# A four-stage embedding kernel on one core: the squared-scale product moved from GpSimd to VectorE, a pair's rows sent together, the token stage reordered

## The chip, the cores and the metric

The kernel runs on one core of one Trainium2 chip. The metric is the device time of one execution in microseconds. Three runs of the kernel before gave 1086.74 us (median), 1082.37 us and 1087.61 us.

## What is computed

The input is 32 images (3 x 96 x 96) and 32 texts of 77 ids. Each image is normalised, mixed over its channels, cut into 36 patches and projected to 192 columns; each id picks a row of a table. So there are 32 pieces of 113 tokens by 192. Four blocks follow, each with a residual: linear attention, a gated feed-forward with one expert of three per piece, an inner-step attention, and a feed-forward with four experts of sixteen per token.

```python
xn = (x - mu) * jax.lax.rsqrt(var + EPS) * ln_w + ln_b
xc = jnp.einsum('bchw,oc->bohw', xn, w) + conv_b[None, :, None, None]
tokens = jnp.einsum('bld,ed->ble', patches, proj_w) + proj_b      # + pos_emb

# the inner step, per head of 16 columns (12 heads)
Z1 = XK @ W1c + b1c
x_hat = (Z1 - mu) / std
grad_out = (gamma * x_hat + beta) - (XV - XK)
g = grad_out * gamma
z = (D * g - jnp.sum(g, -1) - x_hat * jnp.sum(g * x_hat, -1)) / (D * std)
W1n = W1c - XK.T @ (z * eta / m)
out = XQ + ln_fwd(XQ @ W1n + b1n, gamma, beta)
```

With `grad_out * gamma` written out, `x_hat` is multiplied by gamma squared. That product is what the text calls the squared-scale product.

## The kernel before

The kernel is written engine by engine, with semaphores set by hand. Each engine's program is a list that it works off in order; an instruction that waits holds up all that stands behind it on that engine. Pieces are worked on two at a time, so there are 16 pairs, and each stage runs over the pairs with the steps of several pairs interleaved.

Token stage. The images lie in `X`. VectorE takes statistics of each (`patch_stats`), works out the inverse root for 16 images at once (`patch_root`, lines 1539 to 1560), and multiplies by the weight of the normalisation (`patch_scale`). ScalarE subtracts and scales (`patch_normalise`, line 590). TensorE projects three images at a time, a group (`patches`, line 968), with the weights `convT`. ScalarE makes nine products for them (line 574) and three products must be summed for each of the channels: the second and third are in `parts`, and GpSimd adds them to `convT` (line 477). TensorE also makes a bias row from `lnwb` with `convT` and from the convolution's bias with `projT` (`patch_bias`, lines 956 and 959), which VectorE needs for each `patch_add` (line 1583). SyncE copies the result of `patch_add` into `h`, one DMA per image (line 394). GpSimd gathers the text rows into `h`, one indirect DMA per piece (line 465), eight of them ahead of the two sums and 24 behind them.

VectorE then takes statistics of whole pieces in lots (`first_stats`, line 1611, and small steps up to line 1599). `LOTS` gives their bounds: (0, 8), (8, 14), (14, 24), (24, 32). The first lot runs ahead of the attention stage, the others in its pairs 1, 5 and 8. ScalarE may normalise a pair (`att_normalise`, line 603) only once the lot of its first piece is done. Groups 0 to 4 of the images are projected ahead of the attention stage, the later ones inside it, one per pair from pair 3 on; ScalarE normalises group 5 right behind `att_normalise(3)` in its pair 1.

Inner step. In round t VectorE makes `xh` (`ttt_hat`, line 1920) and other steps of earlier pairs, lines 1936 to 1998. GpSimd multiplies `xh` by `gam2` into `t1` (`ttt_gamma`, line 495). VectorE adds `dl` to get `gg` (line 1944), then the product with `xh`, a sum by head and a product with the rate (lines 1948 to 1953). GpSimd makes `xs` (`ttt_along`, line 502), and VectorE subtracts (`ttt_step`, line 1959). TensorE turns that into a gradient (line 1250), sends the sum through `ttt_project` (line 1288), and builds the new weights, with a copy on ScalarE (line 741). GpSimd also sends the rows of pair t - 3 to their experts, one indirect DMA for each of eight choices (`dispatch`, line 513): seven behind `xs` of round t, and the eighth between `t1` and `xs` of round t + 1.

Of the kernel before, what the change touches and what calls it, by code (L numbers as in the profile page):

```python
# [10 lines left out]
ALU = mybir.AluOpType  # L11
# [38 lines left out]
LOTS = ((0, 8), (8, 14), (14, 24), (24, 32))  # L50
# [26 lines left out]
def when(eng, sem, n):  # L77

    if not isinstance(n, int) or n > 0:
        eng.wait_ge(sem, n)  # L80
# [22 lines left out]
def patch_after(t):  # L103

    return t + AHEAD - 3 if 3 <= t and t + AHEAD - 3 < PATCHES else None
# [64 lines left out]
def build(nc, x_d, ids_d, lnwb_d, convb_d, projT_d, projb_d, pos_d, table_d, att_d, attp_d, gate0_d,  # L170
# [3 lines left out]
    with ctx:  # L174
# [288 lines left out]
        def _(pool):  # L463
# [7 lines left out]
            for b in range(B // 4):  # L471
                gather(b)


            pool.wait_ge(S["tok_prod"], 1)
            for o in (1, 2):
                nc.gpsimd.tensor_tensor(convT[:, :, :, :], convT[:, :, :, :], parts[:, o - 1], ALU.add)\
                    .then_inc(S["tok_bias0"], 1)
                pool.wait_ge(S["tok_bias0"], o)
            for b in range(B // 4, B):  # L480
                gather(b)
# [8 lines left out]

            def ttt_gamma(t):

                pool.wait_ge(S["ttt_xh"], t + 1)
                when(pool, S["ttt_g"], t)
                G.tensor_tensor(t1[:, :], xh[:, :], gam2[:, :, :].rearrange("p i c -> p (i c)"), ALU.mult)\  # L495
                 .then_inc(S["ttt_t1"], 1)
# [22 lines left out]
            for t in range(STEPS):  # L519
                if t < PAIRS:  # L520
                    ttt_gamma(t)
                if 0 <= t - 4 < PAIRS:
                    dispatch(t - 4, 7, 8)
                if t < PAIRS:
                    ttt_along(t)
                if 0 <= t - 3 < PAIRS:
                    dispatch(t - 3, 0, 7)
# [41 lines left out]
        def _(act):  # L569
# [69 lines left out]
            att_normalise(0)  # L639
            att_normalise(1)  # L640
            att_xT(0)
# [64 lines left out]
            def ttt_normalise(t):  # L706
                act.wait_ge(S["ln_ready"], 7 + 2 * t // HALF)
                when(act, S["ttt_xT"], t - 1)
                normalise(t, t % 2, S["ttt_xn"])
# [126 lines left out]
            act.wait_ge(S["ln_ready"], 7)  # L836
# [101 lines left out]
        def _(pe):  # L938
# [13 lines left out]
            def patch_bias():  # L952
                pe.wait_ge(S["tok_w"], 1)
                pe.wait_ge(S["tok_bias0"], 2)
                for k in range(CHUNKS):
                    pe.matmul(wide[0][0:ROWS, 0, 0:C], xgb[:, 1, k, :], convT[:, k // 2, k % 2, :],
                              start=(k == 0), stop=False)
                for k in range(CHUNKS):
                    ins = pe.matmul(wide[0][0:ROWS, 0, 0:C], xgb[:, 0, k, :], projT[:, k // 2, k % 2, :],
                                    start=False, stop=(k == CHUNKS - 1))  # L960
                ins.then_inc(S["tok_bias_mm"], 1)
# [97 lines left out]
            def gate0_mean(half):  # L1059

                c = slice(half * HALF, (half + 1) * HALF)
                pe.wait_ge(S["ln_ready"], 5 + half)
# [423 lines left out]
        def _(dve):  # L1486
# [127 lines left out]

            patch_stats(0, HALF)
            patch_root(0)
            patch_scale(0)
# [4 lines left out]
            patch_stats(HALF, 22)  # L1622
            patch_add(1)
            patch_scale(3)
            patch_stats(22, 27)
            patch_add(2)
            patch_scale(4)
            patch_stats(27, B)
            patch_add(3)
            first_stats(0)  # L1630
            patch_add(4)

# [99 lines left out]
            for t in range(PAIRS):  # L1732
# [3 lines left out]
                att_keys(t, slot)  # L1736
                if patch_after(t + 1):
                    patch_scale(patch_after(t + 1))
# [8 lines left out]
                if t == 1:  # L1747
                    first_stats(1)
                if t == 5:
                    first_stats(2)  # L1750
                if t == 8:
                    first_stats(3)
# [188 lines left out]
            def ttt_inner(t):  # L1941

                dve.wait_ge(S["ttt_t1"], t + 1)
# [445 lines left out]
```

## Time and profile before

| | before |
|---|---|
| median of three runs | 1086.74 us |
| profiled execution | 1086.47 us |
| its span | 1084.6 us |
| TensorE matmul busy | 934.0 us (86%) |
| VectorE busy | 634.7 us (59%) |
| ScalarE busy | 399.9 us (37%) |
| GpSimd busy | 393.8 us (36%) |

The span runs from the first instruction to the last; some 2 us lie around it. A busy share is an average over stages that have different limits. The stages can be told apart in the timeline: tokens up to about 47 us, the linear attention up to 210, the first feed-forward up to 406, the inner step up to 678, the sixteen experts up to 1027, the final sums to the end. The granted clock is the share of TensorE's full clock that it was given; it has two levels, 1.00 (2.4 GHz) and 0.50 (1.2 GHz), and a stretch can show a mean of both.

### The profile page before, as it was taken

The page shows a single profiled execution, that of the slowest core. Times are in us where ns is not written, and L with a number is a line of the kernel's source. Part 1 is how long each engine was busy: PE and PEld are TensorE (multiplying, and loading weights), DVE is VectorE, ACT ScalarE, POOL GpSimd, SP SyncE. Part 2 cuts the span into 40 slices and gives each one's busy share as a digit, 9 for nine tenths or more (in the row PEclk, how much of TensorE's full clock was granted, in tenths as well). Part 3 has the DMA queues.
Part 4 walks back from the last instruction along what each step waited for, and adds up shares of the span by engine and source line. Part 5 has one row for each costly group of instructions (what it writes and reads, how often), then busy time and mean ns, then how long its engine had stood idle before and what let it go on. Part 6 is the DMA issues. An engine that isn't in the chain of part 4 may idle for free.

```text
span 1084.6 us, 19920 instructions
## 1 busy us (share of the span) xinstructions
PE 934.0 (86%) x4896; PEld 706.9 (65%) x4897; DVE 634.7 (59%) x2281; ACT 399.9 (37%) x984; POOL 393.8 (36%) x442
## 2 busy tenths in 40 slices
PE   2689999899999998998998987999999999999600
PEld 1568787687677776777777766666666666666400
DVE  7565564624433336778789777665555555555456
ACT  4233322223222334556566543353333333333200
POOL 6700000000000001166566566656666566665500
PEclk9899999989999999998798785799999999999855
DMA  8200199999999309211111121332222222222297
GB/s 268 62 6 7 26 275 241 238 233 232 226 231 231 69 1 218 69 53 49 49 52 49 49 65 62 92 85 77 73 80 73 77 77 77 77 77 72 74 283 208
DMA packets 110320, 123.68 MB, mean 114 GB/s; under 512 B 11773, under 2 KB 100649, under 8 KB 109675
## 3 DMA queue, kind: packets, MB, share of 16 engines
q1 hardware_dynamic: 92526, 92.88, 36.6%
q0 software_dynamic: 13824, 27.21, 7.7%
q10 hardware_dynamic: 3904, 2.78, 1.0%
q8 instruction: 33, 0.54, 0.2%
q14 instruction: 33, 0.27, 0.1%
HBM read 45.79 MB, written 76.15 MB: 112 GB/s over the span
## 4 chain that ended last, share of the span: by engine, by line
PE 67%; DVE 14%; issue 7%; DMA 5%; POOL 3%; ACT 3%; ACTq 0%; DVEq 0%; SPq 0%; POOLq 0%
PE wide L1341 16%; PE bank L1360 8%; PE wide L1134 7%; PE bank L1152 6%; PE wide L1005 4%; DMA out<-inner 3%; PE bank L1350 3%; PE bank L1332 2%; PE wide L1288 2%; PE bank L1011 2%; PE bank L1143 2%; PE bank L1055 1%; PE wide L1266 1%; PE bank L1068 1%; PE wide L1224 1%
## 5 line engine op out<-in xcount | busy, mean ns | idle before, releaser
L1341 PE MATMUL wide<-early,inner 97*128 (+1 forms) x512 | 195.4, 505 | 5.3 <-issue 4.7
L495 POOL TENSOR_TENSOR inner<-inner 113x384 f32<-113x384 f32 x16 | 16.1, 1004 | 392.3 <-DVE inner L1920 392.1
L513 POOL DMA_INDIRECT slots<-rows,slot_s x128 | 126.9, 991 | 74.6 <-DVE slot_s L2026 39.8
L545 POOL DMA_INDIRECT ycomb<-inner,dest x116 | 116.7, 1006 | 51.7 <-issue 46.7
L1341 PEld LDWEIGHTS wide<-early,inner 97*128 97x128 f32 (+1 forms) x512 | 90.6, 193 | 53.3 <-issue 16.5
L1360 PE MATMUL bank<-early,inner 97*128 (+1 forms) x512 | 108.4, 333 | 0.7 <-DVE inner L2053 0.7
L798 ACT COPY inner<-bank 96x256 f32<-96x256 f32 x128 | 47.1, 368 | 148.0 <-PE bank L1332 147.9
L1134 PE MATMUL wide<-rows,xT 97*113 (+1 forms) x256 | 97.1, 503 | 1.8 <-issue 1.8
L2038 DVE COPY inner<-inner 128x1 f32<-128x1 f32 x116 | 17.9, 154 | 128.5 <-PE wide L1341 97.3
L556 POOL TENSOR_TENSOR inner<-inner 128x192 f32<-128x192 f32 x116 | 67.4, 581 | 66.2 <-ACT inner L805 35.2
L1360 PEld LDWEIGHTS bank<-early,inner 97*128 97x128 f32 (+1 forms) x512 | 80.9, 191 | 5.3 <-issue 1.8
L1152 PE MATMUL bank<-rows,early 128*113 x384 | 69.6, 332 | 7.7 <-DVE early L1821 7.7
L1152 PEld LDWEIGHTS bank<-rows,early 128*113 128x113 f32 x384 | 63.7, 181 | 18.9 <-issue 18.7
L1812 DVE SCALAR_TENSOR_TENSOR h<-bank,gone,h 113x192 f32<-113x192 f32 x32 | 13.4, 418 | 81.4 <-PE bank L1152 81.4
L805 ACT ACTIVATE inner<-inner 128x192 f32<-128x192 f32 x116 | 42.1, 363 | 51.1 <-DVE inner L2041 51.0
L1332 PEld LDWEIGHTS bank<-ident,inner 128*96 128x96 f32 x256 | 32.9, 129 | 42.7 <-issue 26.2
L1134 PEld LDWEIGHTS wide<-rows,xT 97*113 97x113 f32 (+1 forms) x256 | 42.3, 183 | 23.9 <-issue 6.0
L1350 PE MATMUL bank<-ident,inner 128*96 128x128 f32 x256 | 50.7, 280 | 4.3 <-POOL inner L556 2.8
L1224 PE MATMUL wide<-inner,xT 96*113 96x384 f32 (+1 forms) x128 | 50.1, 537 | 0.0
L1332 PE MATMUL bank<-ident,inner 128*96 128x128 f32 x256 | 49.9, 276 | 0.0
L1005 PE MATMUL wide<-early,xT 96*113 96x384 f32 x128 | 49.4, 533 | 0.6 <-ACT xT L616 0.6
L2053 DVE TENSOR_SCALAR inner<-bank,inner 128x192 f32<-128x192 f32 x116 | 48.1, 415 | 3.0 <-PE bank L1360 2.9
(306 smaller groups left out, 1862.8 us busy)
## 6 DMA issues: line engine op xcount, KB each, us to landing
slots<-early SPq DMA_DIRECT2D x116, 388.0 KB, 9.1
inner<-slots SPq DMA_DIRECT2D x128, 97.0 KB
inner<-ycomb SPq DMA_DIRECT2D x16, 672.0 KB
early<-in_m SPq DMA_DIRECT2D x1, 4608.0 KB
rows<-in_x SPq DMA_DIRECT2D x4, 864.0 KB, 7.5
rows<-in_f SPq DMA_DIRECT2D x2, 1728.0 KB
out<-inner ACTq DMA_DIRECT2D x16, 168.0 KB
early<-in_m SPq DMA_DIRECT2D x1, 2304.0 KB
```

Of the source, the lines that this page charges most:

```text
L513: G.indirect_dma_start(out=slots_d, out_offset=bass.IndirectOffsetOnAxis(ap=slot_s[:, t, k:k + 1], axis=0), in_=rowbuf[:, slot, k, :], in_ ...
L545: G.indirect_dma_start(out=ycomb_d, out_offset=bass.IndirectOffsetOnAxis(ap=dest[:, slot, :], axis=0), in_=ys[:, slot % 2, :], in_offset=N ...
L556: G.tensor_tensor(ac[:, slot % 2, :], pr[:, slot % 2, :], sg[:, slot % 2, :], ALU.mult)\
L1005: ins = pe.matmul(wide[0][0:N, i, 0:2 * C], xT[0:HC, slot, k, i, :], watt[0:HC, k, C:3 * C], start=(k == 0), stop=(k == 1))
L1134: ins = pe.matmul(wide[i][0:N, n, 0:384], xT[0:rows, slot, k, i, :], w1[0:rows, bass.ds(e, 1), k, 384 * n:384 * n + 384], start=(k == 0), ...
L1152: ins = pe.matmul(bank[3][0:N, i * 256:i * 256 + C], hT[:, i, k, :], w2[:, bass.ds(e, 1), k, :], start=(k == 0), stop=(k == FT - 1))
L1224: ins = pe.matmul(wide[0][0:N, i, 0:2 * C], xT[0:rows, t % 2, k, i, :], wtok[0:rows, k, 0:2 * C], start=(k == 0), stop=(k == 1))
L1332: ins = pe.transpose(bank[0][0:HC, k * 128:k * 128 + 128], xb[:, slot, k * HC:k * HC + HC], ident[:, :])
L1341: ins = pe.matmul(up[slot % 2][:, 0:2 * I1], xTm[0:nrow, slot % 2, k, :], m1[0:nrow, bass.ds(e, 1), k, :], start=(k == 0), stop=(k == 1))
L1350: ins = pe.transpose(bank[1][0:HC, k * 128:k * 128 + 128], ac[:, slot % 2, k * HC:k * HC + HC], ident[:, :])
L1360: ins = pe.matmul(bank[3][:, 0:C], aT[0:nrow, slot % 2, k, :], m2[0:nrow, bass.ds(e, 1), k, :], start=(k == 0), stop=(k == 1))
L2053: V.tensor_scalar(ys[:, slot % 2, :], bank[3][:, 0:C], weight[:, slot, :], None, ALU.mult)\
```

## The change

- `LOTS` has five lots: (0, 2), (2, 6), (6, 14), (14, 24), (24, 32). The first is taken ahead of group 2's `patch_add`, the second behind that of group 4, the third in pair 1, the fourth in pair 5 and the fifth in pair 8.
- The two sums into `convT` are made by VectorE (`patch_weights`), behind `patch_root(0)`. GpSimd sends its 32 gathers in one row.
- In `patch_bias` the product with `projT` comes first and the one with `convT` waits for those sums.
- The statistics of the second half of the images are split otherwise; the last four are taken in pair 0 of the attention stage, behind `att_keys`.
- ScalarE's `att_xT(0)` stands ahead of `att_normalise(1)`.
- In the inner step VectorE makes `t1` itself, at the head of `ttt_inner`; GpSimd's `ttt_gamma` is gone, and all eight DMAs of pair t - 3 follow `xs` of round t.

```diff
-LOTS = ((0, 8), (8, 14), (14, 24), (24, 32))
+LOTS = ((0, 2), (2, 6), (6, 14), (14, 24), (24, 32))
@@ GpSimd
-            for b in range(B // 4):
-                gather(b)
-            pool.wait_ge(S["tok_prod"], 1)
-            for o in (1, 2):
-                nc.gpsimd.tensor_tensor(convT[:, :, :, :], convT[:, :, :, :], parts[:, o - 1], ALU.add)\
-                    .then_inc(S["tok_bias0"], 1)
-                pool.wait_ge(S["tok_bias0"], o)
-            for b in range(B // 4, B):
+            for b in range(B):
                 gather(b)
...
-            def ttt_gamma(t):
-                pool.wait_ge(S["ttt_xh"], t + 1)
-                when(pool, S["ttt_g"], t)
-                G.tensor_tensor(t1[:, :], xh[:, :], gam2[:, :, :].rearrange("p i c -> p (i c)"), ALU.mult)\
-                 .then_inc(S["ttt_t1"], 1)
...
                 if t < PAIRS:
-                    ttt_gamma(t)
-                if 0 <= t - 4 < PAIRS:
-                    dispatch(t - 4, 7, 8)
-                if t < PAIRS:
                     ttt_along(t)
                 if 0 <= t - 3 < PAIRS:
-                    dispatch(t - 3, 0, 7)
+                    dispatch(t - 3, 0, 8)
@@ ScalarE
             att_normalise(0)
+            att_xT(0)
             att_normalise(1)
-            att_xT(0)
...
-                act.wait_ge(S["ln_ready"], 7 + 2 * t // HALF)
+                act.wait_ge(S["ln_ready"], 8 + 2 * t // HALF)
@@ TensorE
                 pe.wait_ge(S["tok_w"], 1)
-                pe.wait_ge(S["tok_bias0"], 2)
                 for k in range(CHUNKS):
-                    pe.matmul(wide[0][0:ROWS, 0, 0:C], xgb[:, 1, k, :], convT[:, k // 2, k % 2, :],
+                    pe.matmul(wide[0][0:ROWS, 0, 0:C], xgb[:, 0, k, :], projT[:, k // 2, k % 2, :],
                               start=(k == 0), stop=False)
+                pe.wait_ge(S["tok_bias0"], 1)
                 for k in range(CHUNKS):
-                    ins = pe.matmul(wide[0][0:ROWS, 0, 0:C], xgb[:, 0, k, :], projT[:, k // 2, k % 2, :],
+                    ins = pe.matmul(wide[0][0:ROWS, 0, 0:C], xgb[:, 1, k, :], convT[:, k // 2, k % 2, :],
                                     start=False, stop=(k == CHUNKS - 1))
@@ VectorE
+            def patch_weights():
+                dve.wait_ge(S["tok_prod"], 1)
+                link(V.tensor_tensor(convT[:, :, :, :], convT[:, :, :, :], parts[:, 0], ALU.add))
+                V.tensor_tensor(convT[:, :, :, :], convT[:, :, :, :], parts[:, 1], ALU.add).then_inc(S["tok_bias0"], 1)
+
             patch_stats(0, HALF)
             patch_root(0)
+            patch_weights()
             patch_scale(0)
             patch_scale(1)
             patch_bias()
             patch_add(0)
             patch_scale(2)
-            patch_stats(HALF, 22)
+            patch_stats(HALF, 18)
             patch_add(1)
             patch_scale(3)
-            patch_stats(22, 27)
+            patch_stats(18, 20)
+            first_stats(0)
             patch_add(2)
             patch_scale(4)
-            patch_stats(27, B)
+            patch_stats(20, 24)
             patch_add(3)
-            first_stats(0)
+            patch_stats(24, 28)
             patch_add(4)
+            first_stats(1)
...
                 att_keys(t, slot)
+                if t == 0:
+                    patch_stats(28, B)
...
                 if t == 1:
-                    first_stats(1)
+                    first_stats(2)
                 if t == 5:
-                    first_stats(2)
+                    first_stats(3)
                 if t == 8:
-                    first_stats(3)
+                    first_stats(4)
...
             def ttt_inner(t):
+                dve.wait_ge(S["ttt_xh"], t + 1)
+                V.tensor_tensor(t1[:, :], xh[:, :], gam2[:, :, :].rearrange("p i c -> p (i c)"), ALU.mult)\
+                 .then_inc(S["ttt_t1"], 1)
                 dve.wait_ge(S["ttt_t1"], t + 1)
```

## Rows read from the trace of the kernel before

**Rows 1.** The page's chain of work that ended last, by engine

```profile
PE 67%; DVE 14%; issue 7%; DMA 5%; POOL 3%; ACT 3%; ACTq 0%; DVEq 0%; SPq 0%; POOLq 0%
```

**Rows 2.** Timeline of the token stage: start us, us, engine, line, operation [idle before <-releaser]

```profile
16.95 2.97 DVE L1505 SCALAR_TENSOR_TENSOR early<-early 128x16 f32<-128x16 f32 x1
...
17.25 5.35 POOL L477 TENSOR_TENSOR early<-early 128x1152 f32<-128x1152 f32 x2
...
17.56 1.76 ACT L581 ACTIVATE early<-ones,convb 128x108 f32<-128x108 f32 x6
...
20.16 2.47 DVE L1507 TENSOR_TENSOR early<-early 128x16 f32<-128x16 f32 x1
...
22.75 4.14 PE L956 MATMUL wide<-early 128*108 128x192 f32 x12 [6.68 <-POOL early L477]
...
23.14 0.17 DVE L1559 SCALAR_TENSOR_TENSOR early<-early 128x16 f32<-128x16 f32 x1
...
26.68 2.68 PE L959 MATMUL wide<-early 128*108 128x192 f32 x12
...
31.36 0.36 DVE L1583 TENSOR_TENSOR early<-bank,early 108x192 f32<-108x192 f32 x1 [1.20 <-PE bank L968]
...
36.81 0.33 DVE L1583 TENSOR_TENSOR early<-bank,early 108x192 f32<-108x192 f32 x1
...
41.19 2.17 DVE L1611 BATCH_NORM_STATS2 stats<-h 113x6 f32<-113x192 f32 x8 [1.48 <-DMA h<-early]
...
46.17 0.17 DVE L1599 SCALAR_TENSOR_TENSOR shift<-mean,rstd 113x8 f32<-113x8 f32 x1
...
47.56 0.96 PE L984 MATMUL bank<-ident,xn 113*96 113x113 f32 x4 [7.28 <-ACT xn L603]
...
49.14 5.46 PE L1005 MATMUL wide<-early,xT 96*113 96x384 f32 x8 [0.62 <-ACT xT L616]
...
58.82 2.81 PE L1005 MATMUL wide<-early,xT 96*113 96x384 f32 x8
```

**Rows 3.** Timeline of the attention stage, pairs 1 and 2, ScalarE and VectorE

```profile
68.22 0.98 ACT L603 ACTIVATE xn<-h,shift,rstd 113x192 f32<-113x192 f32 x2
69.11 1.47 ACT L590 ACTIVATE rows<-rows,early 128x216 f32<-128x216 f32 x3
...
72.31 0.17 DVE L1599 SCALAR_TENSOR_TENSOR shift<-mean,rstd 113x6 f32<-113x6 f32 x1
...
72.87 0.96 DVE L1573 TENSOR_TENSOR early<-rows,early 128x216 f32<-128x216 f32 x3
```

**Rows 4.** Timeline of one round of the inner step

```profile
553.74 1.48 DVE L1998 TENSOR_TENSOR rows<-inner 113x8 f32<-113x8 f32 x1
...
554.15 1.03 POOL L495 TENSOR_TENSOR inner<-inner 113x384 f32<-113x384 f32 x1
555.21 0.56 DVE L1944 TENSOR_TENSOR inner<-inner 113x384 f32<-113x384 f32 x1
```

**Rows 5.** VectorE's groups by line, 415 to 655 us: busy us, mean ns, idle before

```profile
L1944 DVE TENSOR_TENSOR inner<-inner 113x384 f32<-113x384 f32 x16 | 8.9, 555 | 5.5 <-POOL inner L495 5.5
...
L1936 DVE SCALAR_TENSOR_TENSOR inner<-inner 113x4 f32<-113x4 f32 x14 | 8.0, 568 | 0.0
...
L1998 DVE TENSOR_TENSOR rows<-inner 113x8 f32<-113x8 f32 x13 | 6.2, 475 | 0.4
```

**Rows 6.** Busy time by window: PE, PEld, DVE, ACT, POOL, granted clock, DMA share, GB/s

```profile
507.00:526.00 19.00, 17.69 (x65) 13.92 (x66) 12.75 (x51) 9.97 (x22) 10.52 (x11) 0.56 0.13 43
542.00:557.50 15.50, 14.92 (x98) 11.44 (x96) 14.29 (x52) 10.75 (x25) 10.39 (x11) 1.00 0.15 52
```

**Rows 7.** Timeline of GpSimd in the same round

```profile
545.49 1.00 POOL L513 DMA_INDIRECT slots<-rows,slot_s  x1 [2.50 <-DVE slot_s L2026]
546.80 0.97 POOL L513 DMA_INDIRECT slots<-rows,slot_s  x1 [0.30 <-issue]
...
557.26 1.07 POOL L502 TENSOR_TENSOR inner<-inner 113x384 f32<-113x384 f32 x1 [0.60 <-DVE inner L1951]
```

More of the change, by code:

```diff
@@ L835, in _ @@
             ins.then_inc(S["gate1_scaled"], 1)
-            act.wait_ge(S["ln_ready"], 7)
+            act.wait_ge(S["ln_ready"], 8)
             act.wait_ge(S["ffn_xT"], PAIRS)
@@ L1061, in gate0_mean @@
                 c = slice(half * HALF, (half + 1) * HALF)
-                pe.wait_ge(S["ln_ready"], 5 + half)
+                pe.wait_ge(S["ln_ready"], 6 + half)
                 pe.matmul(bank[0][0:HC, 0:2 * HALF].rearrange("p (k b) -> p k b", k=2), ones[0:N, 0:HC],
```

## The prediction

> **What bounds the kernel now.** I read first the page's chain of work that ended last: TensorE holds 67% of it and VectorE 14%, GpSimd 3% [rows 1]. So an edit pays only in a stretch where TensorE waits. Then I followed the chain in order of time and found two such stretches that the diff touches: the token stage, where the first attention matmul starts at 49.14 us and the second pair's at 58.82 us [rows 2], and the 16 rounds of the inner step, 415 to 655 us, where each round runs VectorE, TensorE, ScalarE, VectorE in a ring. The timeline of the token stage shows what fills it, the timeline of one round what VectorE does ahead of the sum `gg`, and the groups by line over all rounds how often. FFN, the expert blocks and the final sums have no edit; they should only move.
>
> **Token stage, the two sums into convT.** GpSimd makes them, 5.35 us for both [rows 2]. What is to be seen is beside them: a VectorE step of 128x16 elements takes 2.97 us and another 2.47 us, where the same kind is 0.17 us a few rows on (the last step of the root) [rows 2]. So the root of the variance is stretched by 5.1 us in all. Without the GpSimd sums it ends at 23.31 - 5.1 = 18.2 us. ScalarE is then itself the later one: it ends its work for the bias at 19.32, so the scaling of the images starts 4.0 us earlier than now. VectorE gains the two sums of 128x1152. No row has this size on VectorE; from below, the 0.55 us of 384 elements [rows 4] times three is 1.65 less fixed parts, say 1.2 us each; from above GpSimd's own 2.7 us each. I take 1.35 each, nearer to VectorE's own row, so they end at 20.9 us. They are waited for by TensorE only in the second half of the bias product, since the projT half now comes first and needs ScalarE alone. TensorE so starts at 19.35 and not at 22.75, and keeps its 4.14 + 2.68 us [rows 2]: bias done at 26.2 instead of 29.36, **3.2 us earlier**. With 2.7 us a sum the second half would wait for 0.2 us, no more. The 24 later gathers start 5.5 us earlier too, but they were not on the path.
>
> **Token stage, the smaller first lot.** Now the statistics of the first eight images wait for the rows of group 2: its sum starts at 36.81, the statistics begin at 41.19 when the rows have landed, that is 4.05 us after the sum's end, and end at 46.34 [rows 2]. In the new order the first lot has two images and needs group 0 alone. Its sum was at 31.36, now 28.2, so its rows land at 28.5 + 4.05 = 32.6 us. VectorE is by then through the other steps it is given first, about 32. Eight statistics take 2.17 us, so two take 0.55; the 2.95 us of small steps behind them stay [rows 2]. The first lot is ready at 36.1 us. The price is on VectorE's queue: the sum of group 2, the scaling of group 4 (0.97 us) and so its matmuls stand behind that lot. TensorE is through with group 4 at about 39.6 (40.3 now, from the idle time ahead of 47.56) and turns the first pair at once: first attention matmul at 40.7 instead of 49.14. If the clock is still high it takes 2.8 us as at 58.82 and not 5.46 as at 49.14 [rows 2], ending at 43.5. But VectorE now has the second lot (four images, 1.1 + 2.95 us) from 40.4 to 44.5, so the keys start at 44.5, one us late. From keys to the second pair's matmul it was 4.1 us; now four statistics of raw images lie in it (0.27 us for 192 elements makes 0.3 for 216, so 1.2 us), but the query no longer waits for a slow TensorE, and I get 3.7 us. The second pair's matmul starts at 48.2 instead of 58.82: **10.6 us earlier**.
>
> **What the lots give back.** This is the step that I would miss by looking at the first matmul alone. Pair 3 (images 6 and 7) was in the first lot, and its normalising on ScalarE ran at 68.22, with the scaling of patch group 5 right behind it at 69.11 (1.47 us). Now it belongs to the third lot, whose small steps end where those of the second lot do now, at 72.48, plus two more images (0.55): 73.0 [rows 3]. Normalising then ends at 74.0, the scaling of group 5 at 75.5, and VectorE, which took up that group at 72.87 [rows 3], waits until 75.5. The query, the sums and TensorE's matmuls of group 5 stand behind this on VectorE: **2.6 us given back**. I count it whole, since each step of this part of the attention is a ring of the same engines. Net for the token stage and attention: 10.6 - 2.6 = **8.0 us**.
>
> **Inner step.** Now GpSimd's product of `xh` and `gam2` takes 1.03 us at 554.15, and VectorE's 113x8 product at 553.74 lasts 1.48 us beside it; only then does `gg` start, at 555.21 [rows 4]. Unstalled that product is 0.17 us. Over the rounds the stall falls on one of three places. Line 1936 has 8.0 us for 14 where 0.15 each would be 2.1 (5.9 lost); line 1998 has 6.2 us for 13 where 0.17 each would be 2.2 (4.0 lost); line 1944 has 5.5 us of idle time for the GpSimd product itself [rows 5]. That is 15.4 us. The Trainium skill (SBUF — State Buffer, "Who interferes with whom") says that a VectorE instruction with two SBUF inputs and a GpSimd instruction that reads SBUF exclude each other for the whole instruction; by that all 15.4 us go, while by a port that is merely shared out some of the 1.48 us would stay. The row ends with GpSimd's instruction, which speaks for the first. In return VectorE gets one 113x384 product per round: 0.55 us of work, 0.59 from one start to the next dependent one, 16 x 0.59 = 9.4 us. Net 15.4 - 9.4 = **6.0 us**. In the few rounds at low clock VectorE waits for TensorE anyway; there the stall was 0.5 and the product is 0.6, so nothing is lost or won. In rounds with the stall in line 1936 the rows for ScalarE come 1.3 us earlier too, some tenths more. I take 6.2. Bounds: 3 us if half of the rounds turn out bound by ScalarE's copies and expert scaling, 9 if ScalarE's earlier rows count in each.
>
> **Eight rows in one go.** GpSimd has the same number of DMAs. Their starts are 1.31 us apart once and then 1.27 (0.97 and 0.30 idle) [rows 7]. From the first at 545.49 the eighth ends at 555.4. Behind it in the queue waits the product `xs`, which starts at 557.26 now and would be due at 556.5. Cover 1.1 us; in the two rounds where line 1944 now waits longest it is 0.2 us. I cost it at nothing; without cover a round pays what is late.
>
> **The sum.** The profiled run took 1086.47 us, its span is 1084.6, and the median of three is 1086.74, so it is a typical one. 1086.5 - 8.0 - 6.2 = 1072.3; I say **1072.5 us**.
>
> **Rivals.** (a) *The clock falls in the token stage.* Now TensorE is idle for 7.28 us up to 47.56 [rows 2] and the first attention matmuls run at half rate: 5.46 for 2.81 us. In the new order it still idles for about 3 us ahead of group 4 and works little until 40.7. If the clock falls there, 2.7 us go: 1075. The Trainium skill (TensorE: Matmul & The Clock Gate, Part 1) says that the state depends on recent activity and that its phase is not tied to the kernel's start, so that one kernel can show different counts of slow matmuls; by that this case could come and go between runs.
> (b) *Other rounds at low clock.* A round at a granted 0.56 takes 19.0 us, one at 1.00 takes 15.5 [rows 6]. A shorter round meets other moments. Two more such rounds cost 7 us: 1079.5. Two fewer: 1065.5.
> (c) *The slower side: the shorter round makes TensorE's pauses fall so that the clock is low in six more rounds.* 6 x 3.5 = 21 us against 14.2 won: 1093. It decides from the fourth such round (no change) on. For it speaks that two rounds of this kind exist now; against it, that pauses get shorter.
> (d) *GpSimd's burst is late.* Were its DMAs 1.6 us apart, `xs` would be about 1.6 us late in 12 rounds: 19 us, 1091. All rows show 1.3.
> (e) *The stall doesn't go* but only moves to the product `xs`, which GpSimd keeps: 9.4 us paid, nothing freed, 1086.5 - 8.0 + 9.4 = 1088. Against it: the long rows stand beside line 495 alone [rows 4].
>
> **Chances.** Forecast 0.48; (a) 0.20; (b) two more 0.13, two fewer 0.07; (c) 0.05; (d) 0.03; (e) 0.04. A measurement here tells about 0.5% (5.4 us) from no change, so faster means under 1081.3: forecast, (a), both of (b) but for a part: 0.84. Same 0.10, slower 0.06. The range for 8 in 10 runs from two low rounds fewer (1065) less a little to two more: 1064 to 1081.
>
> **What would show it.** Right: VectorE's lines 1505 and 1507 at 0.2 us in the first 20 us; first attention matmul near 41, second pair's near 48; a wait of VectorE for ScalarE's group 5 near 65; lines 1936 and 1998 at 0.15 and 0.17 us in every round; rounds at full clock near 15.0 instead of 15.5. Wrong: idle time of VectorE before line 1959 for GpSimd, more stretches at 0.5 of the clock between 415 and 655, or TensorE's group 4 later than 41 us.

## The result and the profile after

The changed kernel takes 1051.59 us (median of 4 runs, 1049.09 to 1057.2) where the kernel before, run beside it, takes 1084.55 us (1081.49 to 1087.61): a ratio of 0.9711, interval 0.967 to 0.9753. The profiled execution took 1053.41 us, its span is 1051.4 us, 33.2 us less than before. The forecast of 1072.5 us had the direction right and less than half of the size; the time lies 12 us below the range.

The page of the kernel after: busy time and share of each engine, then the chain that ended last, by engine (the line that answers to [rows 1]) and by line.

```profile
PE 911.7 (87%) x4896; PEld 687.1 (65%) x4897; DVE 632.6 (60%) x2315; ACT 399.7 (38%) x984; POOL 376.8 (36%) x424
...
PE 64%; DVE 12%; POOL 8%; issue 7%; DMA 6%; ACT 2%; SPq 0%; ACTq 0%; DVEq 0%; POOLq 0%
PE wide L1321 16%; PE bank L1340 8%; PE wide L1114 8%; POOL slots L497 7%; PE bank L1132 6%; DMA out<-inner 3%; PE wide L985 3%; PE bank L1330 3%; PE bank L1312 3%; PE bank L991 2%; PE bank L1123 2%; PE bank L948 2%; PE bank L1035 2%; PE bank L1048 1%; PE wide L1268 1%
```

Two things are new. TensorE's matmul busy time fell by 22.3 us (934.0 to 911.7), though it has no less work (4896 matmuls in both): it ran the same matmuls at a higher clock. And GpSimd's row DMAs (line 497, 513 before) now hold 7% of the chain, where GpSimd as a whole held 3% [rows 1].

**Token stage.** Timeline of the kernel after (columns as in [rows 2]). Lines 1485, 1487, 1539, 1563, 1591, 1579 and 985 are 1505, 1507, 1559, 1583, 1611, 1599 and 1005 before; 1598 and 1599 are the two new sums, 939 and 935 the two halves of the bias product.

```profile
16.90 0.17 DVE L1485 SCALAR_TENSOR_TENSOR early<-early 128x16 f32<-128x16 f32 x1
17.31 0.17 DVE L1487 TENSOR_TENSOR early<-early 128x16 f32<-128x16 f32 x1
...
17.68 1.76 ACT L561 ACTIVATE early<-ones,convb 128x108 f32<-128x108 f32 x6
...
17.94 0.17 DVE L1539 SCALAR_TENSOR_TENSOR early<-early 128x16 f32<-128x16 f32 x1
...
18.03 1.35 DVE L1598 TENSOR_TENSOR early<-early 128x1152 f32<-128x1152 f32 x1
...
19.42 1.36 DVE L1599 TENSOR_TENSOR early<-early 128x1152 f32<-128x1152 f32 x1
19.49 3.84 PE L935 MATMUL wide<-early 128*108 128x192 f32 x12 [3.46 <-ACT early L561]
...
23.17 2.11 PE L939 MATMUL wide<-early 128*108 128x192 f32 x12
...
31.57 0.62 DVE L1591 BATCH_NORM_STATS2 stats<-h 113x6 f32<-113x192 f32 x2 [0.53 <-DMA h<-early]
...
34.80 0.16 DVE L1579 SCALAR_TENSOR_TENSOR shift<-mean,rstd 113x2 f32<-113x2 f32 x1
...
41.05 2.83 PE L985 MATMUL wide<-early,xT 96*113 96x384 f32 x8 [0.62 <-ACT xT L596]
...
44.26 0.17 DVE L1579 SCALAR_TENSOR_TENSOR shift<-mean,rstd 113x4 f32<-113x4 f32 x1
...
48.09 2.17 PE L985 MATMUL wide<-early,xT 96*113 96x384 f32 x6
...
62.11 0.17 DVE L1579 SCALAR_TENSOR_TENSOR shift<-mean,rstd 113x8 f32<-113x8 f32 x1
62.32 0.99 ACT L583 ACTIVATE xn<-h,shift,rstd 113x192 f32<-113x192 f32 x2 [4.74 <-DVE shift L1579]
63.21 1.47 ACT L570 ACTIVATE rows<-rows,early 128x216 f32<-128x216 f32 x3
...
64.78 0.97 DVE L1553 TENSOR_TENSOR early<-rows,early 128x216 f32<-128x216 f32 x3 [2.03 <-ACT rows L570]
```

The two stretched steps of the root are 0.17 us each instead of 2.97 and 2.47 [rows 2], the sums take 1.35 and 1.36 us on VectorE and end at 20.78 us, before TensorE wants them. The first attention matmul is at 41.05 us (49.14 before), the second pair's at 48.09 (58.82). VectorE then waits 2.03 us for ScalarE's scaling of group 5, which stands behind the normalising of pair 3. The fourth pair's matmul is at 69.75 us where it was at 77.82: 8.1 us remain, and 8.0 at the first matmul of the feed-forward (203.8 against 211.8).

**Inner step.** Groups by line over the rounds of the kernel after (line, engine, operation, shapes, count, busy us, mean ns, idle time before). Lines 1927, 1992 and 1938 are 1936, 1998 and 1944 in [rows 5]; 1935 is the new product.

```profile
L1935 DVE TENSOR_TENSOR inner<-inner 113x384 f32<-113x384 f32 x16 | 9.2, 573 | 0.0
L1938 DVE TENSOR_TENSOR inner<-inner 113x384 f32<-113x384 f32 x16 | 9.0, 562 | 0.6
...
L1992 DVE TENSOR_TENSOR rows<-inner 113x8 f32<-113x8 f32 x13 | 2.3, 174 | 0.4
L1927 DVE SCALAR_TENSOR_TENSOR inner<-inner 113x4 f32<-113x4 f32 x14 | 2.1, 151 | 0.0
```

The stalls are gone: 151 ns instead of 568, 174 instead of 475, and 0.6 us of idle time ahead of the sum instead of 5.5. VectorE pays 9.2 us for them. So far this is the forecast. But the 16 rounds, from the first subtraction of VectorE (line 1953, 1959 before) to the last, took 211.3 us, 25.1 less and not 6. The windows of these stretches in the kernel before and after (window, its length, busy time and instructions of TensorE, its weight loads, VectorE, ScalarE and GpSimd, then the granted clock, DMA share, GB/s) show that TensorE's clock is part of it; first before:

```profile
419.68:656.11 236.43, 212.50 (x1216) 168.57 (x1214) 188.29 (x693) 132.87 (x295) 126.95 (x126) 0.88 0.22 63
```

and after:

```profile
410.80:622.10 211.30, 193.44 (x1221) 152.60 (x1219) 186.34 (x707) 133.18 (x295) 114.63 (x111) 0.97 0.25 71
```

The granted clock rose from 0.88 to 0.97: TensorE was at 0.50 for some 58 us of the first window and 12 us of the second. From subtraction to subtraction the rounds, in order, were (us):

```
before 12.7 14.8 13.9 15.4 15.8 15.3 19.1 16.3 15.3 15.9 15.3 19.1 16.2 15.4 15.8
after  12.8 14.5 13.7 14.0 13.9 13.9 14.0 14.6 14.1 14.1 14.2 15.5 13.9 13.9 13.9
```

Cut into three parts, the 15 periods say this. From the copy of the new weights (ScalarE, line 721, 741 before) to the next sum `gg`, VectorE's part: 7.0 us less in all. From the subtraction through TensorE's gradient, `ttt_project` and weights to that copy: 57.8 us instead of 70.5, 12.7 less. This part is 3.7 us now in all rounds but the first three and one of 5.2; before, it was 5.0 to 6.2 in eight of the 15: in six of them the clock fell in it, and in two TensorE was still behind from the low stretch just before. From `gg` to the subtraction: 3.2 us each now, but 6.0 in two of the rounds before (5.4 less). With the 8.9 us that the first round starts earlier (410.80 against 419.68) that is 34.0; the end comes 33.2 earlier, so 0.8 was given back behind the rounds.

The rows that show the difference are TensorE's gradient and `ttt_project` (line 1288) in two rounds before, the first with no wait for the subtraction, the second with one:

```profile
543.70 0.92 PE L1250 MATMUL bank<-inner 113*96 113x97 f32 x8
544.45 1.48 PE L1288 MATMUL wide<-inner,oT 97*113 97x192 f32 x8
...
559.03 0.92 PE L1250 MATMUL bank<-inner 113*96 113x97 f32 x8 [1.37 <-DVE inner L1959]
559.79 2.29 PE L1288 MATMUL wide<-inner,oT 97*113 97x192 f32 x8
```

Behind the wait of 1.37 us the same eight matmuls took 2.29 us and not 1.48: in the 4 us from this gradient's start the granted clock was 0.66, and it was 1.00 in the 4 us from the other's. So it went in all of rounds 2 to 15 of the kernel before. In six of them TensorE waited 1.37 to 1.99 us at the gradient, and each time a stretch at 0.50 began within 1.3 us of the wait's end; in the eight others it did not wait there. What it had waited before, at most 1.02 us, lay ahead of line 1298, and the clock stayed. Which kind a round is was set by VectorE: where its stall fell on line 1998 or on the wait for GpSimd's product, TensorE had the long wait, and where it fell on line 1936, ScalarE's rows came later too and TensorE had none at the gradient. Only the long wait of round 2 is not the stall's: it is there in the kernel after too (1.66 us), with a fall of the clock behind it.

And after, in the same part of a round, with VectorE's steps ahead of it:

```profile
532.55 0.18 DVE L1992 TENSOR_TENSOR rows<-inner 113x8 f32<-113x8 f32 x1
532.64 0.58 DVE L1935 TENSOR_TENSOR inner<-inner 113x384 f32<-113x384 f32 x1
533.25 0.56 DVE L1938 TENSOR_TENSOR inner<-inner 113x384 f32<-113x384 f32 x1
...
535.30 1.08 POOL L486 TENSOR_TENSOR inner<-inner 113x384 f32<-113x384 f32 x1
...
536.47 0.56 DVE L1953 TENSOR_TENSOR inner<-inner 113x384 f32<-113x384 f32 x1
...
537.08 0.92 PE L1230 MATMUL bank<-inner 113*96 113x97 f32 x8 [0.57 <-DVE inner L1953]
```

TensorE waits 0.57 us in place of 1.37. GpSimd's `xs` (line 486) starts with no idle time behind its last DMA: the cover of 1.1 us on which the forecast put the eight DMAs in a row is used up, because this round is now 1.2 us shorter (14.1 for 15.3).

### The profile page after: what moved, and what is told of

Its sections match the earlier page's. It is cut to its first block, busy times and chain, and to the rows that moved or that the text cites. A ratio compares the mean times of both kernels' runs of the same rounds, so it can differ in the third digit from the quotient of the medians.

```text
span 1051.4 us, 19921 instructions
## 1 busy us (share of the span) xinstructions
PE 911.7 (87%) x4896; PEld 687.1 (65%) x4897; DVE 632.6 (60%) x2315; ACT 399.7 (38%) x984; POOL 376.8 (36%) x424
## 4 chain that ended last, share of the span: by engine, by line
PE 64%; DVE 12%; POOL 8%; issue 7%; DMA 6%; ACT 2%; SPq 0%; ACTq 0%; DVEq 0%; POOLq 0%
PE wide L1321 16%; PE bank L1340 8%; PE wide L1114 8%; POOL slots L497 7%; PE bank L1132 6%; DMA out<-inner 3%; PE wide L985 3%; PE bank L1330 3%; PE bank L1312 3%; PE bank L991 2%; PE bank L1123 2%; PE bank L948 2%; PE bank L1035 2%; PE bank L1048 1%; PE wide L1268 1%
## 5 line engine op out<-in xcount | busy, mean ns | idle before, releaser
L497 POOL DMA_INDIRECT slots<-rows,slot_s x128 | 129.9, 1015 | 69.9 <-issue 36.5
L1114 PE MATMUL wide<-rows,xT 97*113 (+1 forms) x256 | 99.5, 513 | 2.0 <-issue 1.9
L1312 PEld LDWEIGHTS bank<-ident,inner 128*96 128x96 f32 x256 | 32.9, 129 | 42.5 <-issue 25.8
L1204 PE MATMUL wide<-inner,xT 96*113 96x384 f32 (+1 forms) x128 | 44.8, 492 | 0.0
```

The lines of the kernel that those rows point to most:

```text
L497: G.indirect_dma_start(out=slots_d, out_offset=bass.IndirectOffsetOnAxis(ap=slot_s[:, t, k:k + 1], axis=0), in_=rowbuf[:, slot, k, :], in_ ...
L1114: ins = pe.matmul(wide[i][0:N, n, 0:384], xT[0:rows, slot, k, i, :], w1[0:rows, bass.ds(e, 1), k, 384 * n:384 * n + 384], start=(k == 0), ...
L1312: ins = pe.transpose(bank[0][0:HC, k * 128:k * 128 + 128], xb[:, slot, k * HC:k * HC + HC], ident[:, :])
```

## The experiments

Three questions stood open: are both parts needed, is it the clock that gives the 18 us which are not in VectorE's part, and what moves the clock. Each run was timed beside the kernel before; the second time in a result is the median of that. A trace is of one execution, and where that one is far from the median it is said.

**One part at a time.** `tok_only` has the token stage alone (new `LOTS`, `patch_weights`, the orders of VectorE and ScalarE); `inner_only` has the inner step alone:

```diff
-                if t < PAIRS:
-                    ttt_gamma(t)
-                if 0 <= t - 4 < PAIRS:
-                    dispatch(t - 4, 7, 8)
...
-                    dispatch(t - 3, 0, 7)
+                    dispatch(t - 3, 0, 8)
...
             def ttt_inner(t):
+                dve.wait_ge(S["ttt_xh"], t + 1)
+                V.tensor_tensor(t1[:, :], xh[:, :], gam2[:, :, :].rearrange("p i c -> p (i c)"), ALU.mult)\
+                 .then_inc(S["ttt_t1"], 1)
```

> The kernel before with the token stage of the change alone (lots, sums on VectorE, order of the bias product); the inner step as before. Theory T (the token stage gave what was forecast, the rest of the gain is the inner step's): 8 us faster than before, about 1077, the third pair's first attention matmul 8 us earlier. Rival R (a shift of all later work against the moments at which the clock is decided is what took away the low rounds): the two rounds of 19 us vanish here too and the time is 1070 or less.

1076.43 us against 1087.55, ratio 0.9913 (0.988 to 0.9946). The first subtraction is at 410.75 us as in the changed kernel, but the rounds took 236.4 us at a clock of 0.88, with two rounds of 19 us, as before. They are the 9th and 14th of the 15 and no longer the 7th and 12th: the earlier start moved them, but it took none away.

> The kernel before with the inner step of the change alone (product on VectorE, eight DMAs in a row); the token stage as before. Theory T: 24 us faster than before, about 1061, no round above 16 us, and TensorE's wait before line 1250's matmuls short in each round. Rival R: only the 6 us of VectorE's stalls, about 1078, with rounds of 19 us left in it.

1068.0 us, 0.9828 (0.9776 to 0.988). Its window of 16 rounds:

```profile
422.40:638.25 215.85, 197.90 (x1220) 155.84 (x1219) 186.48 (x707) 133.25 (x295) 113.80 (x111) 0.95 0.24 70
```

215.9 us, all rounds of 12.8 to 14.8 but one pair of 17.6 and 16.4. The inner step alone brings the clock, less one dip. 11.1 and 19.6 us make 30.7 together, the changed kernel won 33: within the intervals the parts add up.

**The order of the DMAs.** `split78` is the changed kernel with the DMAs as before (seven behind `xs`, the eighth ahead of the next one), `late8` with the eighth behind the next `xs`:

```diff
@@ split78
+                if 0 <= t - 4 < PAIRS:
+                    dispatch(t - 4, 7, 8)
                 if t < PAIRS:
                     ttt_along(t)
                 if 0 <= t - 3 < PAIRS:
-                    dispatch(t - 3, 0, 8)
+                    dispatch(t - 3, 0, 7)
@@ late8
                 if t < PAIRS:
                     ttt_along(t)
+                if 0 <= t - 4 < PAIRS:
+                    dispatch(t - 4, 7, 8)
                 if 0 <= t - 3 < PAIRS:
-                    dispatch(t - 3, 0, 8)
+                    dispatch(t - 3, 0, 7)
```

> The changed kernel, but GpSimd sends seven rows behind xs of a round and the eighth ahead of xs of the next, as before the change. Theory T (the order of the DMAs is worth nothing, since the eighth was waited for by xs either way): within 0.3% of the changed kernel, about 1052. Rival (the single DMA between the two waits cost time of its own): 3 us or more slower than the changed kernel.

1054.16 us, 0.9685 (0.9626 to 0.9744): no difference to the changed kernel, and the rounds took 211.4 us. Sending the eight in one go is neither the gain nor a cost. Its trace shows something else: the granted clock was 0.50 from 39 to 49 us, and the first attention matmuls took 5.46 us (line 987 at 42.16 us) where they took 2.83 in the kernel after.

> The changed kernel, but the eighth row of a pair is sent behind xs of the next round, where GpSimd idles 2.5 us for the next rows. In the changed kernel xs starts right behind the eighth DMA in the rounds of 13.9 us. Theory G (GpSimd's queue now sets the round): the rounds fall below 13.9 us, to about 13.5, and the time by 3 to 5 us to 1048. Rival: VectorE's chain sets it just as tightly, no change.

1053.5 us, 0.9704 (0.9655 to 0.9753): no difference either, rounds of 13.9 to 14.5 from the fourth on. GpSimd's timeline of `late8` in one round (start, us, engine, line, operation, idle before):

```profile
604.50 0.97 POOL L497 DMA_INDIRECT slots<-rows,slot_s  x1 [0.30 <-issue]
607.17 1.08 POOL L486 TENSOR_TENSOR inner<-inner 113x384 f32<-113x384 f32 x1 [1.70 <-DVE inner L1947]
```

`xs` now waits 1.70 us for VectorE, and the round is no shorter. So the chain of the changed kernel runs through GpSimd's DMAs, but the ring through VectorE is as long: taking GpSimd out of it gives nothing.

**What moves the clock.** `dve_delay` makes VectorE's new product three times, 1.2 us more ahead of the sum in each round. `gp_dummy` lets GpSimd make a product of the old kind again, into `xs`, which it overwrites later; VectorE keeps its own, and the DMAs are in the order of before, which `split78` had shown to be worth nothing (cut: that order, and the wait of `ttt_along` for the product):

```diff
@@ dve_delay
-                dve.wait_ge(S["ttt_t1"], t + 1)
+                for n in range(1, 3):
+                    dve.wait_ge(S["ttt_t1"], 3 * t + n)
+                    V.tensor_tensor(t1[:, :], xh[:, :], gam2[:, :, :].rearrange("p i c -> p (i c)"), ALU.mult)\
+                     .then_inc(S["ttt_t1"], 1)
+                dve.wait_ge(S["ttt_t1"], 3 * t + 3)
@@ gp_dummy
+            def ttt_gamma(t):
+                pool.wait_ge(S["ttt_xh"], t + 1)
+                when(pool, S["ttt_zz"], t)
+                G.tensor_tensor(xs[:, :], xh[:, :], gam2[:, :, :].rearrange("p i c -> p (i c)"), ALU.mult)\
+                 .then_inc(S["ttt_dum"], 1)
```

> The changed kernel, where VectorE makes the same product t1 three times in a row in each round, 1.2 us more on its path, with nothing for GpSimd to collide with. Theory C (a longer pause of TensorE ahead of line 1230's matmuls lets its clock fall): the rounds go from 14.0 to 15.2 us by the delay alone and some of them to 16 to 19 by the clock; the granted clock of the 16 rounds falls from 0.97 to about 0.90, and the time is 25 us or more above the changed kernel, about 1078. Rival P (the clock has nothing to do with VectorE's share of the round): 15 x 1.2 = 18 us at most, about 1070, clock at 0.97.

1089.19 us against 1086.31, 1.0021 (0.9999 to 1.0043): 38 us above the first result of the changed kernel (1051.59) and 31 above its second (1058.21, below), where 15 rounds of 1.2 us make 18. The whole gain is gone. The trace is of the slowest of its ten executions (1096.33 us); in the window, TensorE's busy time is 30 us longer for the same matmuls:

```profile
412.93:666.14 253.21, 223.06 (x1222) 179.18 (x1222) 203.98 (x737) 132.82 (x293) 111.59 (x111) 0.84 0.21 59
```

TensorE's summary of its gradient matmuls (what it sat idle for, us, times) shows the longer pause, in `dve_delay`:

```profile
L1230 PE MATMUL bank<-inner x128: 246/249/477, 413.5 to 668.0; 113*96 113x97 f32 x128
its engine sat idle before it (us, times) until:
  DVE inner L1957: 20.7, 13
```

and in the kernel after:

```profile
L1230 PE MATMUL bank<-inner x128: 246/248/455, 411.6 to 624.6; 113*96 113x97 f32 x128
its engine sat idle before it (us, times) until:
  DVE inner L1953: 8.4, 13
```

1.6 us a time instead of 0.65. Of 11 waits of 1.23 us and more in rounds 2 to 15 nine had a stretch at 0.50 begin in them or within 1.7 us behind them, two had not.

> The changed kernel, where GpSimd still makes its product of xh and gam2 in each round (into xs, which is overwritten) with the row order of before, while VectorE makes its own t1. Theory S (two inputs in SBUF on both engines exclude each other): VectorE's small instructions beside it are 1.4 us long again, the rounds are 15 us and more, the time is about 20 us above the changed kernel, 1072. Rival (VectorE's longer work was the matter, not the port): no instruction is stretched, the time is within 5 us of the changed kernel.

1086.5 us, 0.9981 (0.9944 to 1.0017). Two steps of VectorE are stretched in its groups by line: the one of 113x4 elements, 151 ns in the kernel after, and the sum `gg`, 562 ns there.

```profile
L1950 DVE TENSOR_TENSOR inner<-inner 113x384 f32<-113x384 f32 x15 | 13.4, 891 | 0.5
L1939 DVE SCALAR_TENSOR_TENSOR inner<-inner 113x4 f32<-113x4 f32 x14 | 6.9, 492 | 0.0
```

That is 4.9 us for the sum and 4.8 for the small step, 9.7 in all, and yet the kernel loses 28 to 35 us (against 1058.21 and 1051.59): four rounds of 19 us are back, at a clock of 0.84. The sum's part is four rounds in which GpSimd's product ran inside it. One of them:

```profile
465.63 1.81 DVE L1950 TENSOR_TENSOR inner<-inner 113x384 f32<-113x384 f32 x1
466.01 1.01 POOL L486 TENSOR_TENSOR inner<-inner 113x384 f32<-113x384 f32 x1
...
470.71 1.61 PE L1242 MATMUL bank<-inner 113*96 113x97 f32 x8 [1.82 <-DVE inner L1965]
```

In these four rounds TensorE waited 1.81 or 1.82 us for the subtraction and the clock fell; in four of those in which only the small step was stretched it waited 0.57 or 0.58 us and the clock stayed. One GpSimd instruction beside VectorE's steps undoes the change, most of it by way of the clock.

**The clock by itself.** Two matmuls on constants (`cmat` and `maskT`, into the bank that the gradient overwrites) fill the pause ahead of the gradient:

```diff
             def ttt_grad(t):
-                pe.wait_ge(S["ttt_zz"], t + 1)
                 when(pe, S["rt_tTs"], t - 1)
+                for _ in range(2):
+                    pe.matmul(bank[2][0:HC, 0:388].rearrange("p (a c) -> p a c", a=4), cmat[:, :],
+                              maskT[:, :].rearrange("p (a c) -> p a c", a=1).broadcast_to([HC, 4, KA]),
+                              start=True, stop=True)
+                pe.wait_ge(S["ttt_zz"], t + 1)
```

> The kernel before, with two matmuls of constants (about 0.65 us each at full clock) that TensorE makes in each round of the inner step while it waits for VectorE's zz ahead of line 1250; their result is overwritten. Theory C (TensorE's pause there is what drops its clock, and the lost clock was two thirds of the inner step's gain): though TensorE has more to do, the low rounds and the short dips vanish and the time falls by 8 to 18 us to 1067 to 1077. Rival P (the clock follows the moment of the round, not the pause): no gain, 1085 to 1090.

The expectation failed: 1089.74 us against 1087.55, 1.0031 (1.0004 to 1.0059). The clock rose to 0.95 and the rounds of 19 us went, but one of 18.1 stayed and most others became 15.8 to 16.5 us, since the filler itself stands in the way where the pause is shorter than it: from the subtraction to the weights it is 4.7 us in most rounds, where it was 3.7 or 4.1 at full clock. One matmul less:

> The kernel before with one matmul of constants in TensorE's pause instead of two. Theory C: short enough to fit in the pause (1.37 us) and enough to keep the clock; rounds of 19 us vanish and full-clock rounds stay at 15.3; 6 to 10 us faster than before, about 1078. Rival: the filler stands in the way as two did (rounds of 15.8), no gain.

1080.99 us, 0.9922 (0.9892 to 0.9951): a gain of 5 us on the kernel before, though the trace, of the slowest of its six executions, has a clock of only 0.90 in the rounds and two rounds of 19 us.

The run that tells pause from round length is `delay_fill`: the delay of `dve_delay` with the two matmuls of `before_fill`.

> The kernel with VectorE's 1.2 us of delay in each round (37 us above the changed kernel, clock 0.84 in the rounds), and in addition two matmuls of constants in TensorE's pause ahead of line 1230's. VectorE's path, and so the length that a round has at full clock, stay as with the delay alone. Theory C (TensorE's pause, not the length of the round, costs the clock): granted clock back to 0.95 or more, no round above 16, 12 to 18 us faster than with the delay alone, about 1073. Rival L (the round's length against the moments of the clock decides): clock stays near 0.84, the time near 1089 or above.

1073.49 us against 1085.97, 0.9885 (0.9831 to 0.994). The filler gives back 15.7 us of what `dve_delay` lost; what is left against the changed kernel that was timed beside it (1058.21, below) is 15.3 us, near the 18 that the delay costs on VectorE. Its window:

```profile
413.41:641.55 228.14, 212.49 (x1282) 159.22 (x1280) 202.99 (x738) 132.28 (x293) 114.83 (x111) 0.98 0.23 66
```

The clock is 0.98 at rounds of 15.1 to 15.8 us from the fourth on, as long as those of the kernel before at full clock. Against `dve_delay` VectorE's part of the rounds is the same but for 1.5 us (123.2 against 124.7), and the part from the subtraction to the weights is 20.1 us shorter (56.8 against 76.9). So it is not the length of a round that costs the clock, but what TensorE does in its pause.

> The changed kernel with one matmul of constants in TensorE's pause. Its pause there is 0.6 us in the full-clock rounds, the matmul 0.65. Theory C: the one or two rounds of 15 us vanish (2 us won), some tenths per round are lost by standing in the way; within 3 us of the changed kernel. Rival (even short pauses cost clock that a filler gives back): 3 us or more faster.

One such matmul in the changed kernel: 1052.93 us, 0.9707 (0.9657 to 0.9757), clock 0.99 and 209.6 us for the rounds. The interval overlaps that of the changed kernel timed beside it (below): no gain that can be told.

**The lots.** The forecast put 2.6 us of loss on pair 3 being in the third lot. `lots28` has it in the second:

```diff
-LOTS = ((0, 2), (2, 6), (6, 14), (14, 24), (24, 32))
+LOTS = ((0, 2), (2, 8), (8, 14), (14, 24), (24, 32))
```

> The changed kernel with lots (0, 2), (2, 8), (8, 14), (14, 24), (24, 32), so that pair 3 is in the second lot again. Theory (ScalarE's wait for the third lot in pair 1 gives back 2.7 us, as forecast): VectorE's group 5 comes up without that wait, two more statistics (0.55 us) ahead of the first keys; 2.1 us faster than the changed kernel. Rival: the second lot's 0.55 us and the rest of the pair's chain eat it, no difference.

1054.42 us, 0.9743 (0.9698 to 0.9788), between the two results of the changed kernel: neither a gain nor a loss can be told. Its timeline has ScalarE's normalising of pair 3 and the scaling of group 5 with no wait:

```profile
42.10 4.69 PE L985 MATMUL wide<-early,xT 96*113 96x384 f32 x8 [0.62 <-ACT xT L596]
...
45.56 0.17 DVE L1579 SCALAR_TENSOR_TENSOR shift<-mean,rstd 113x6 f32<-113x6 f32 x1
...
46.91 0.56 DVE L1663 TENSOR_SCALAR early<-wide 113x384 f32<-113x384 f32 x1 [1.18 <-PE wide L985]
...
50.69 2.81 PE L985 MATMUL wide<-early,xT 96*113 96x384 f32 x8
...
60.08 0.99 ACT L583 ACTIVATE xn<-h,shift,rstd 113x192 f32<-113x192 f32 x2
60.96 1.47 ACT L570 ACTIVATE rows<-rows,early 128x216 f32<-128x216 f32 x3
...
64.71 0.96 DVE L1553 TENSOR_TENSOR early<-rows,early 128x216 f32<-128x216 f32 x3
```

The wait is gone, but the trace can't price it. The second pair's matmul is at 50.69 us instead of 47.74 in the changed kernel timed beside it, and the fourth pair's at 71.36 instead of 69.41. The bigger lot is not why: it was done at 45.73, and VectorE then stood 1.18 us for TensorE, whose first attention matmuls started 1.1 us later (42.10 against 41.01) and took 4.69 us instead of 2.83, at a granted clock of 0.51 from 40 to 46 us. The first lot, which the edit doesn't touch, was also ready 1.6 us later than there (36.40 against 34.76), behind rows whose DMA landed late. From the second to the fourth pair `lots28` made up 1.0 us of the 2.95. What the edit is worth without these two is not shown.

> The changed kernel once more, as the yardstick of the runs beside it: 1052, between 1048 and 1058.

The changed kernel once more, beside `delay_fill`, `after_fill1` and `lots28`: 1058.21 us, 0.9761 (0.9716 to 0.9805), with one round of 19.1 and a next of 16.5 us at a clock of 0.94 in the rounds, which took 217.6 us. So a round at low clock still comes in some executions of the changed kernel, and its gain is 27.8 us here where it was 33.0 the first time.

## Why the prediction was wrong

**Token stage: right, step by step.** Net 8.0 us forecast, 8.1 measured at the fourth pair. Sums at 1.35 us each (1.35, 1.36), root done at 18.2 (18.1), bias halves by 26.2 (TensorE's second half ends at 25.3), first attention matmul 40.7 (41.05), second pair's 48.2 (48.09). The step of "what the lots give back" is there too: the second pair is 10.7 us earlier and the fourth 8.1, 2.7 given back where 2.6 were forecast, and VectorE waits for group 5 until 64.8 us. `tok_only` confirms the whole: 11.1 us by medians (5.9 to 13.1 by the interval), 8.9 by the start of the inner step. Rival (a) came true in two of the ten traces with this token stage, `split78` and `lots28`, which fits its chance of 0.20; in both, VectorE's first statistics of pieces started at 32.9 us or later, 0.6 to 1.8 later than in the other eight. Its price of 2.7 us is what the slow matmuls cost in `split78` (5.46 for 2.83 us), but the second pair's matmul was 4.3 us late there (52.34 against 48.09), since the first had also started 1.1 us late. That the kernel after had the full clock at that place in its trace is in part luck.

**Stalls of VectorE: right.** 15.4 us freed less 9.4 paid, taken as 6.2; VectorE's part of the rounds fell by 7.0, and the product costs 573 ns. Of the stall nothing is left: 151 and 174 ns. That does not tell a port that is locked from one that is shared out, as the forecast had it, since GpSimd's product is gone altogether. `gp_dummy` says more. The Trainium skill's rule (SBUF — State Buffer, "Who interferes with whom"), by which two such instructions exclude each other, agrees with its sum of 1.81 us: GpSimd's product took its usual 1.01, and the sum ended 0.42 us behind it, as if it had run only then, although its record begins 0.38 us ahead of GpSimd's. Rival (e), that the stall only moves to `xs`, fell. So did (d): a DMA of GpSimd takes 1.02 us on the mean where it took 0.99 before, and `late8` shows that nothing is to be had from taking them out of the way of `xs`.

**The clock: this step failed.** The forecast said of the rounds at low clock that "the stall was 0.5 and the product is 0.6, so nothing is lost or won", and left them as they were. It counted two such rounds, and let them change at random: two more or two fewer, rival (b). In truth the clock fell in six of the 15 rounds, each time behind a wait for the subtraction of 1.37 to 1.99 us, five times one that VectorE's stall had made; two of the six became rounds of 19 us. So the stall cost clock as well, and the sum had nothing for it. From the subtraction to the weights the rounds gave 12.7 us, and 5.4 more between `gg` and the subtraction: 18.1 us which the sum did not hold. Some 1.3 of them are not the clock's: in three rounds ScalarE's expert scaling was the later one, where that part took 4.1 us and now takes 3.7. 1072.5 less 18.1 is 1054.4, the profiled run took 1053.4. The size is that of the executions with no round of 19 us; with one, as in the trace of `after_again`, the same two parts gave 12.4 us.

The direction could have been had. The argument for rival (c) said that pauses get shorter and took it as a reason against a loss only; read to its end it is a reason for a gain. The rival had the mechanism and the wrong side. `dve_delay` (longer pause, clock 0.84, 31 to 38 us for a delay of 18) and `delay_fill` (pause filled, clock 0.98) show that the pause moves the clock in these rounds.

**What stays open.** A filler both shortens the idle time and adds matmuls, so which of the two the clock answers to isn't told apart. Nor is it shown that every long wait costs it: two of the 11 in `dve_delay` did not. And it is open why the clock sometimes falls behind a short wait: in the six traces with the new inner step and no filler or delay, rounds 2 to 15 had 70 waits of 0.46 to 0.80 us at the gradient, and it fell at five of them, with a round of 17.6 or 19.1 us in two traces (`inner_only`, `after_again`) and one of 15.5 in three. The Trainium skill (TensorE: Matmul & The Clock Gate, Part 1) says that the phase of the clock's state isn't tied to the kernel's start; the 1049 to 1063 us that the changed kernel's runs scatter over would agree, but no run here shows the cause.

## What to carry to other kernels

In a ring of engines in which TensorE pauses each round, look at the granted clock over the whole loop before you price a microsecond on another engine: here 1.2 us of VectorE's time in each round was worth 31 to 38 us in all and not 18, because it came with clock lost. Look also at where TensorE's idle time lies: in the kernel before the clock fell behind each wait of 1.4 us or more at the gradient, and behind none of those of at most 1.0 us at another place. Work that GpSimd does beside VectorE's steps can cost far more than its own share, so even a product that takes VectorE's time can be cheaper there. And when a rival says that shorter pauses make a loss unlikely, price the gain too.

## What was not expected of the hardware

TensorE's clock fell in rounds whose single waits for the subtraction were only 1.4 to 2.0 us long, with TensorE busy for 88 to 90% of the time (212.50 of 236.43 us before, 223.06 of 253.21 in `dve_delay`). In the kernel before six of six such waits had a stretch at 0.50 begin behind them; in the kernel after one of twelve waits of 0.46 to 0.65 us had, and the clock over the rounds was 0.97. Two matmuls on constants per round brought the rounds from 0.84 to 0.98 at no change of the work. And a VectorE sum of 113x384 elements that had begun 0.38 us ahead of GpSimd's product took 1.81 us instead of 0.56.
